# One shared feed-forward unit moved from behind the expert tiles to ahead of them, and a first load in halves

## The chip, the cores and the metric

The kernel runs on one core of one Trainium2 chip. Its time is the device time of a run in microseconds (us); the lower the better. The engines are called as the profile calls them: PE (TensorE matmuls), PEld (its weight loads), DVE (VectorE), ACT (ScalarE), POOL (GpSimd), SP (SyncE, which here only issues DMAs and waits). A name with a q behind it (SPq, POOLq) is the engine's own queue.

## The reference

The input x has 8 batches of 512 tokens of 128 floats. The whole is one transformer block, all in float32:

```python
xn = layernorm(x)
# attention without a softmax: q, k, v each from a two-layer network with an exact gelu
q, k, v = mlp_q(xn), mlp_k(xn), mlp_v(xn)
scores = (q @ k.T) / sqrt(128 * 256) * tril(ones)
attention = layernorm(scores @ v) * ln_w + ln_b
# feed-forward: one shared expert for every token, and 2 of 12 routed experts
geglu = lambda h: a * gelu(g)          # a, g = the two halves of h
ys = geglu(xn @ Ws1 + bs1) @ Ws2 + bs2          # shared, hidden size 256
w = softmax over the two largest of (xn @ Wr + br) / 1.5, else 0
yr = sum over e of w[e] * (geglu(xn @ We1[e] + be1[e]) @ We2[e] + be2[e])   # hidden size 384
out = x + attention + ys + yr
```

## The kernel before

Each engine has its own program, written out by hand, and the programs meet in semaphores. The order of work in an engine is the order of its lines. The stages are:

- **Load and normalise.** SP loads x in five groups (`load_x`, L300: batches 0, 1, 2-3, 4-5, 6-7; the semaphores are `x_in[g]`), and constants and weights between them. DVE takes the statistics of a group (`a_stats`, L648), the moments and the shift (`a_shifts`), POOL the root (`a_root`), DVE and ACT normalise two tiles of a batch each, and PE transposes. Float32 operands are split into a high and a low part, and a product takes three matmuls (`split_mm`, L1159).
- **The network for q, k, v.** 24 items, three for each batch. `hidden` is the first layer on PE, `gelu` is ACT, `second` (L1223) the second layer on PE. Beside it the router chooses two experts for each token (DVE) and counts the places (`ranks` on PE, after items 0, 4, 10, 15 and 22). POOL scatters every token's row into the region of its expert in memory, with one indirect DMA for each 128 rows (`push`, L400).
- **Shared units.** The shared expert is done by batches: one unit is `shared_up(b, 0)`, `shared_up(b, 1)` and `shared_down(b)` on PE (L1272, L1289), `shared_gate` on ACT and `shared_product` on DVE. `add_shared(b)` on DVE adds the result to `x_all`, where the output is summed. `AHEAD = 4` (L69) says how the eight units are spread: units 0 to 2 stand between the network and the attention, unit 3 is put in at the end of the attention, the first half of unit 4 stands ahead of the first tile, and its second half and units 5 to 7 stand behind the last tile.
- **Attention**, eight batches: `diag`, `keys`, `states`, `attend` on PE, with masks and sums on DVE.
- **Expert tiles.** 43 tiles of 256 rows. SP loads each tile's rows and its expert's weights (L339, L331), PE transposes the rows and makes three slices up (`expert_up`, lines L1160 to L1162 through `split_mm`) and three down (`expert_down`, L1385), ACT and DVE work between, ACT weighs the rows, and POOL scatters them to the tensor `result` in memory, two indirect DMAs for each tile (`scatter_rows`, L412).
- **The end.** When the tiles that hold rows have landed, SP loads the results of batches 2, 3 and 0 (both choices) and the first choice of batches 4, 1, 5, 6, 7 (`LOADS`, `ADDING_LOADS`, L369 to L372). POOL, behind its last scatter, loads the second choice of those five with DMAs that add to what lies in SBUF (L438 to L441; each waits for the first choice of its batch). DVE adds all to `x_all` (`add_choice` L1114, `add_both` L1126, `add_shared` L906, `add_last` L1119, in the order of L1131 to L1153), and SP stores a batch when the count `x_add` says that it is summed (`SUMMED`, `HALF_SUMMED`, L373 to L378). Batch 7 is last, and is stored in halves.

PE's program has no other way through: what stands behind the last tile on PE starts when that tile's last product is issued.

Of the kernel before, what the change touches and what calls it, by code (L numbers as in the profile page):

```python
# [20 lines left out]
P = 128  # L21
BATCH, SEQ, D = 8, 512, 128
TOKENS = BATCH * SEQ
TPB = SEQ // P
TILES = TOKENS // P
E, TOP = 12, 2
HS, HR = 2 * D, 3 * D
CS, CR = HS // P, HR // P
# [29 lines left out]
ITEMS = 3 * BATCH  # L58
# [7 lines left out]
UP_BANKS = (4, 5, 6, 7)  # L66


AHEAD = 4  # L69
PAIRS = ((6, 7), (0, 1), (4, 5))  # L70
SETS = ((0, 1, 2, 3), (4, 5, 6, 7))
STATS_AT = {1: 7}
# [6 lines left out]
BIAS_AT = {j + 2: b for j, b in SCALE_AT.items()}  # L79

EARLIER = AHEAD + 2 * BATCH
SUMMED = {2: EARLIER + 2, 3: EARLIER + 5, 0: EARLIER + 7, 4: EARLIER + 8, 1: EARLIER + 10, 5: EARLIER + 11, 6: EARLIER + 13}
HALF_SUMMED = (EARLIER + 15, EARLIER + 16)

DOWN_FREE = {6: EARLIER + 4, 7: EARLIER + 9}


LOADS = (2, 3, 0)
# [37 lines left out]
def block_kernel(nc, x, first_consts, route_consts, last_consts, bias_cols, bias_rows, w1, w2, ws1, ws2, expert1, expert2,  # L126
# [6 lines left out]
    x_tiled = x.rearrange("b (t p) d -> p (b t) d", p=P)  # L133
# [8 lines left out]
    with ctx:  # L142
# [3 lines left out]
        def sem(name):  # L146
            return ctx.enter_context(nc.semaphore(name))

        def sems(*names):
            return [sem(n) for n in names]  # L150

        x_all = sb("x_all", [P, TILES, D])
        xT_hi, xT_lo = sb("xT_hi", [P, TOKENS], fp32r), sb("xT_lo", [P, TOKENS], fp32r)
# [15 lines left out]
        ws1_hi, ws1_lo = sb("ws1_hi", [P, 2 * HS], fp32r), sb("ws1_lo", [P, 2 * HS], fp32r)  # L169
# [50 lines left out]
        first_in, route_in, last_in, cols_in, rows_in, w1_in, w2_in, shared_in = sems(  # L220
            "first_in", "route_in", "last_in", "cols_in", "rows_in", "w1_in", "w2_in", "shared_in")
        x_in = [sem(f"x_in{g}") for g in range(len(GROUPS))]
        a_two = [sem(f"a_two{g}") for g in range(len(GROUPS))]
        set_up, numbered, cast, w1_high, w1_low, ws1_high, ws1_low, q_bias, ln_bias = sems(
            "set_up", "numbered", "cast", "w1_high", "w1_low", "ws1_high", "ws1_low", "q_bias", "ln_bias")
        a_stat, a_step, a_var, a_rstd, a_shift = sems("a_stat", "a_step", "a_var", "a_rstd", "a_shift")
        a_xn, a_xn_act, a_tr, a_st, a_hi, a_lo, a_lg = sems(
            "a_xn", "a_xn_act", "a_tr", "a_st", "a_hi", "a_lo", "a_lg")
# [18 lines left out]
        def batch(ap, b):  # L247
            return ap[:, b * TPB:(b + 1) * TPB, :]

        def half(ap, n):  # L250
            return ap[:, n * TPB // 2:(n + 1) * TPB // 2, :]

        def tiles_of(g):
            b, n = GROUPS[g]
# [6 lines left out]
        def shared_banks(b, c):  # L261

            if b < AHEAD - 1:
                return bank[4 + c], bank[c]
            if b == AHEAD - 1:
                return bank[4 + 2 * c], bank[5 + 2 * c]
            if (b, c) == (AHEAD, 0):
                return bank[0], bank[1]
            return bank[4 + c], bank[6 + c]
# [29 lines left out]
        def _(sp):  # L299
            def load_x(g):  # L300
                sp.dma_start(x_all[:, tiles_of(g), :], x_tiled[:, tiles_of(g), :]).then_inc(x_in[g], 16)

            load_x(0)
            sp.dma_start(cst1[:, :], first_consts).then_inc(first_in, 16)
            load_x(1)
            sp.dma_start(w1_sb[:, :, :], w1.rearrange("n p d -> p n d")).then_inc(w1_in, 16)
# [135 lines left out]

        @block.scalar
        def _(act):
            act.wait_ge(set_up, 5)
            nc.scalar.activation(table_in[:, :], half_neg[:, 0:1], ACT.Gelu)

# [48 lines left out]
            for m in range(ITEMS):  # L496
                b, n = m // 3, m % 3
# [115 lines left out]
        def _(dve):  # L613
# [34 lines left out]
            def a_stats(g):  # L648
                at = tiles_of(g)
                dve.wait_ge(x_in[g], 16)  # L650
                for t in range(at.start, at.stop):
                    last = nc.vector.bn_stats(stats[:, t, :], x_all[:, t, :])
                last.then_inc(a_stat, 1)

# [228 lines left out]
            def shared_product(b, c):  # L883
                n = CS * b + c
                dve.wait_ge(d_a, n + 1)
                dve.wait_ge(d_gate, n + 1)
                if b >= 2 and c == 0:
                    dve.wait_ge(d_y, b - 1)
                nc.vector.scalar_tensor_tensor(shared_act[:, b % 2, c, :], shared_banks(b, c)[1][:, :], bcol[:, B_S1 + c:B_S1 + c + 1],
                                               gate_sb[:, c, :], ALU.add, ALU.mult).then_inc(d_act, 1)  # L890
# [15 lines left out]
            def add_shared(b):  # L906
                dve.wait_ge(d_y, b + 1)
                dve.wait_ge(x_add, last_add[b])
                added(b, nc.vector.tensor_tensor(batch(x_all, b), batch(x_all, b),
                                                 down_bank(b)[:, :].rearrange("p (t d) -> p t d", d=D), ALU.add))  # L910
# [218 lines left out]
                added(b, nc.vector.tensor_tensor(batch(x_all, b), batch(x_all, b), y_in_sb[b][:, 0, :, :], ALU.add))  # L1129

            add_choice(2, 0)  # L1131
            shared_product(4, 1)
            add_choice(2, 1)
            shared_product(5, 0)
            add_choice(3, 0)
            shared_product(5, 1)
            add_shared(4)
            add_choice(3, 1)
            add_choice(0, 0)
            shared_product(6, 0)  # L1140
            add_choice(0, 1)
            shared_product(6, 1)
            add_both(4)
            add_shared(5)
            add_both(1)
            shared_product(7, 0)
            add_both(5)
            shared_product(7, 1)
            add_shared(6)
            add_both(6)  # L1150
            add_both(7)
# [4 lines left out]
        def _(pe):  # L1156
            mm = nc.tensor.matmul

            def split_mm(dst, w_high, w_low, x_high, x_low):  # L1159
                mm(dst, w_high, x_high, start=True, stop=False)  # L1160
                mm(dst, w_high, x_low, start=False, stop=False)  # L1161
                return mm(dst, w_low, x_high, start=False, stop=True)  # L1162
# [28 lines left out]
            def ranks(g):  # L1191

                n = GROUPS[g][1] * TPB
                pe.wait_ge(r_cum, g + 1)
                to = bank[6 + g % 2]
                mm(to[:, 0:E * n], before16[:, :], marks[g][:, :, 1:n + 1], start=True, stop=False)
                last = mm(to[:, 0:E * n], ones16[:, :], cum[g][:, :, 0:n], start=False, stop=True)
                if g == LAST:
                    last = mm(to[:, EG:EG + E], ones16[:, :], cum[g][:, :, n], start=True, stop=True)
                last.then_inc(r_rank, 1)  # L1200
# [22 lines left out]
            def second(m):  # L1223
                n, u = m % 3, m % 2
                pe.wait_ge(b_gelu, m + 1)
                if m >= 2:
                    if (m - 2) % 3 == 2:
                        pe.wait_ge(b_v, (m - 2) // 3 + 1)
                    else:
                        pe.wait_ge(b_evac, evacuated(m - 2))  # L1230
                if n < 2:
                    mm(bank[2 + u][:, :], w2_sb[:, n, :], h_sb[:, u, :], start=True, stop=True).then_inc(b_o, 1)  # L1232
                else:
                    for t in range(TPB):
                        last = mm(bank[2 + u][:, t * D:(t + 1) * D], h_sb[:, u, t * P:(t + 1) * P], w2_sb[:, n, :], start=True, stop=True)  # L1235
                    last.then_inc(b_o, 1)

            pe.wait_ge(first_in, 16)
            transposes(0)
            warm()  # L1240
# [8 lines left out]
            for m in range(ITEMS):  # L1249
                b, n = m // 3, m % 3  # L1250
                if m + 2 < ITEMS:
                    hidden(m + 2)
                if m == 0:
                    logits(1)
                if m == 0:
                    pe.wait_ge(cast, 1)
                    ranks(0)
                second(m)
                if m == 10:
                    ranks(2)  # L1260
                if n == 1 and b + 2 < BATCH:
                    transposes(b + 2)
                if n == 0 and 1 <= b < BATCH - 1:
                    logits(b + 1)
                if m == 4:
                    ranks(1)
                elif m == 15:
                    ranks(3)
                elif m == 22:
                    ranks(4)  # L1270

            def shared_up(b, c):  # L1272
                n = CS * b + c
                gate, to = shared_banks(b, c)
                at = slice(b * SEQ, (b + 1) * SEQ)
                if b and b != AHEAD - 1:
                    pe.wait_ge(d_gate, n - CS + 1)
                cols = slice(HS + c * P, HS + (c + 1) * P)
                split_mm(gate[:, :], ws1_hi[:, cols], ws1_lo[:, cols], xT_hi[:, at], xT_lo[:, at]).then_inc(d_g, 1)
                if b == AHEAD - 1:  # L1280
                    pe.wait_ge(c_out, BATCH - 2 + c)
                elif (b, c) == (AHEAD, 0):
                    pe.wait_ge(c_out, BATCH)
                elif b:
                    pe.wait_ge(d_act, n - CS + 1)
                cols = slice(c * P, (c + 1) * P)
                split_mm(to[:, :], ws1_hi[:, cols], ws1_lo[:, cols], xT_hi[:, at], xT_lo[:, at]).then_inc(d_a, 1)

            def shared_down(b):  # L1289
                pe.wait_ge(d_act, CS * (b + 1))  # L1290
# [49 lines left out]
                        last = mm(to, tile(qT_all, b, i), state[b % 2][:, (i - 1) * P:i * P], start=False, stop=True)  # L1340
                last.then_inc(c_o, 1)

            pe.wait_ge(ws1_low, 1)
            pe.wait_ge(a_hi, BATCH)
            for b in range(AHEAD - 1):
                for c in range(CS):
                    shared_up(b, c)
                if b:
                    shared_down(b - 1)
            pe.wait_ge(r_counted, 2)  # L1350
# [118 lines left out]
```

## Time and profile before

| | |
|---|---|
| time of the runs | 291.29 us median of 3 (290.45 to 291.59) |
| the profiled execution: its own time | 291.03 us |
| its span, from first to last instruction | 288.9 us |
| what lies around the span | 2.13 us |
| PE busy | 281.6 us (97%) |
| DVE, ACT, POOL busy | 234.7, 203.5, 165.6 us |
| granted TensorE clock | full in every slice |
| last tile's last product to the end of the span | from 267.8 to 288.9 us |

The profile is of one execution. Busy PE is not PE at its peak, since matmuls overlap and their ends are modelled; the chain of work that ended last tells more, as it says at each step which instruction released the next. A DMA has three times: when its queue took it (the row of the queue), how long it took from there to its landing (the rows of DMA issues), and who waited for it.

### The profile page before, as it was taken

What the parts mean: (1) busy time and instruction counts of PE and PEld (TensorE: products, weight loads), DVE (VectorE), ACT (ScalarE), POOL (GpSimd) and SP (SyncE); (2) the same over time, 40 slices, a digit from 0 to 9 for tenths busy, and PEclk for the clock granted to TensorE, in tenths of its full rate; (3) what the DMA queues carried; (4) which work ended last, traced back from release to release, by engine and by line L of the source; (5) the groups of instructions that cost most, each with busy time, mean ns of one, the idle gap of its engine ahead of it and who ended that gap; (6) DMA issues with size and microseconds to landing.
All of it is one profiled execution on the core that took longest, in us unless ns stands there. A gap on an engine that the chain in (4) does not pass through costs nothing.

```text
span 288.9 us, 7004 instructions
## 1 busy us (share of the span) xinstructions
PE 281.6 (97%) x2211; PEld 264.0 (91%) x2211; DVE 234.7 (81%) x704; ACT 203.5 (70%) x447; POOL 165.6 (57%) x171
## 2 busy tenths in 40 slices
PE   8999999999999999999999999999999999999994
PEld 8777777689999999999999999999999999999883
DVE  4999995775676849887989898888989898976694
ACT  3697788651223447899999999999998998886330
POOL 3357777777777503677655555555555555555830
PEclk9999999999999999999999999999999999999999
DMA  6925654115459340587787877788787887757898
GB/s 204 301 80 167 198 186 131 48 58 168 144 177 349 113 112 3 146 280 234 267 252 252 248 257 256 240 274 254 246 251 231 252 269 253 240 189 253 277 196 231
DMA packets 40628, 59.85 MB, mean 207 GB/s; under 512 B 5456, under 2 KB 24528, under 8 KB 40368
## 3 DMA queue, kind: packets, MB, share of 16 engines
q1 hardware_dynamic: 35072, 48.13, 54.7%
q0 software_dynamic: 5520, 11.28, 12.2%
q8 instruction: 17, 0.28, 0.4%
q14 instruction: 19, 0.16, 0.2%
HBM read 45.24 MB, written 15.17 MB: 209 GB/s over the span
## 4 chain that ended last, share of the span: by engine, by line
PE 91%; DVE 4%; ACT 1%; DMA 1%; issue 1%; POOL 0%; DVEq 0%; POOLq 0%
PE bank L1385 20%; PE bank L1160 13%; PE bank L1161 13%; PE bank L1162 13%; PE bank L1232 5%; PE bank L1304 4%; PE bank L1360 3%; PE bank L1338 3%; PE bank L1235 3%; PE bank L1315 2%; PE bank L1209 2%; PE bank L1188 2%; PE bank L1340 2%; PE bank L1210 2%; PE bank L1217 2%; PE bank L1329 2%
## 5 line engine op out<-in xcount | busy, mean ns | idle before, releaser
L415 POOL DMA_INDIRECT result<-h_sb,wide x86 | 85.7, 997 | 66.7 <-ACT h_sb L573 52.4
L1160 PE MATMUL bank<-parts_hi,xT_hi 128*128 128x256 f32 x258 | 83.0, 322 | 0.2 <-DVE parts_lo L1048 0.2
L1385 PE MATMUL bank<-down,wide 128*128 128x128 f32 x516 | 78.4, 275 | 0.0
L409 POOL DMA_INDIRECT slot_x<-wide,slot x64 | 62.7, 980 | 21.6 <-issue 19.2
L567 ACT ACTIVATE gate_sb<-bank,down 128x256 f32<-128x256 f32 x129 | 61.3, 475 | 19.2 <-PE bank L1162 18.1
L1162 PE MATMUL bank<-parts_hi,xT_lo 128*128 128x256 f32 x258 | 72.8, 282 | 0.0
L1161 PE MATMUL bank<-parts_lo,xT_hi 128*128 128x256 f32 x258 | 72.6, 281 | 0.0
L1385 PEld LDWEIGHTS bank<-down,wide 128*128 128x128 f32 x516 | 68.2, 191 | 0.3 <-DVE wide L1054 0.2
L1054 DVE SCALAR_TENSOR_TENSOR wide<-bank,down,gate_sb 128x256 f32<-128x256 f32 x129 | 61.5, 477 | 3.5 <-ACT gate_sb L567 1.8
L1160 PEld LDWEIGHTS bank<-parts_hi,xT_hi 128*128 128x128 f32 x258 | 49.2, 191 | 0.6 <-DVE parts_lo L1048 0.6
L1161 PEld LDWEIGHTS bank<-parts_lo,xT_hi 128*128 128x128 f32 x258 | 49.1, 190 | 0.0
L1162 PEld LDWEIGHTS bank<-parts_hi,xT_lo 128*128 128x128 f32 x258 | 48.7, 189 | 0.0
L1043 DVE TENSOR_TENSOR xT_lo<-up,xT_hi 128x768 fp32r<-128x768 f32 x43 | 41.0, 953 | 0.0
L554 ACT ACTIVATE xT_hi<-up 128x768 fp32r<-128x768 f32 x43 | 36.0, 837 | 0.0
L1062 DVE TENSOR_TENSOR h_sb<-bank,down 128x256 f32<-128x256 f32 x43 | 18.3, 425 | 16.8 <-PE bank L1385 16.7
L573 ACT ACTIVATE h_sb<-h_sb,wide 128x128 f32<-128x128 f32 x86 | 29.7, 400 | 1.6 <-DVE h_sb L1062 1.6
L524 ACT ACTIVATE gate_sb<-bank,bcol 128x512 f32<-128x512 f32 x16 | 11.0, 689 | 15.6 <-PE bank L1162 15.6
L468 ACT ACTIVATE h_sb<-bank,bcol 128x512 f32<-128x512 f32 x24 | 16.5, 687 | 6.8 <-PE bank L1232 6.4
L1048 DVE TENSOR_TENSOR parts_lo<-bank,parts_hi 128x256 fp32r<-128x256 f32 x43 | 17.8, 413 | 2.4 <-ACT parts_hi L558 2.4
L558 ACT ACTIVATE parts_hi<-bank 128x256 fp32r<-128x256 f32 x43 | 16.2, 377 | 1.4 <-PE bank L1360 1.4
L1360 PE MATMUL bank<-cst,wide 128*128 128x128 f32 x86 | 16.4, 272 | 0.0
L1232 PE MATMUL bank<-h_sb,w_sb 128*128 128x512 f32 x32 | 16.3, 597 | 0.0
(134 smaller groups left out, 482.1 us busy)
## 6 DMA issues: line engine op xcount, KB each, us to landing
up<-in_expert SPq DMA_DIRECT2D x43, 384.0 KB, 3.4
down<-in_expert SPq DMA_DIRECT2D x43, 259.0 KB, 4.1
wide<-slot_x SPq DMA_DIRECT2D x43, 132.0 KB, 3.2
out<-x_all SPq DMA_DIRECT2D x7, 256.0 KB, 5.5
slot_x<-in_pads SPq DMA_DIRECT2D x12, 132.0 KB
x_all<-in_x SPq DMA_DIRECT2D x3, 512.0 KB, 6.1
wide<-wide SPq DMA_DIRECT2D x3, 512.0 KB, 3.9
kT_all<-result SPq DMA_DIRECT2D x3, 512.0 KB, 5.1
```

The source lines that it names most:

```text
L409: nc.gpsimd.indirect_dma_start(slot_x, bass.IndirectOffsetOnAxis(ap=slot[:, k, t:t + 1], axis=0), wide[k][:, t, :], None).then_inc(pushed[ ...
L415: nc.gpsimd.indirect_dma_start(result, bass.IndirectOffsetOnAxis(ap=xs_sb[j % ROW_RING][:, s, D:D + 1].bitcast(u32), axis=0), ys_sb[:, j % ...
L554: nc.scalar.activation(e1_hi[j % 2], e1_sb[k][:, :], ACT.Copy).then_inc(e_whi, 1)
L567: nc.scalar.activation(egate[:, m % 4, :], bank[UP_BANKS[m % 4]][:, 0:SLOTS], ACT.Gelu, bias=e2_sb[j % WEIGHT_RING][:, CR + c:CR + c + 1]) ...
L573: nc.scalar.activation(ys_sb[:, j % RESULT_RING, n, :], ys_sb[:, j % RESULT_RING, n, :], ACT.Copy, scale=xs_sb[j % ROW_RING][:, n, D + 1:D ...
L1043: nc.vector.tensor_tensor(e1_lo[j % 2], e1_sb[j % WEIGHT_RING][:, :], e1_hi[j % 2].bitcast(fp32), ALU.subtract).then_inc(e_lo, 1)
L1054: nc.vector.scalar_tensor_tensor(eact[:, j % 2, c, :], bank[UP_BANKS[m % 4]][:, SLOTS:2 * SLOTS], e2_sb[j % WEIGHT_RING][:, c:c + 1], egat ...
L1160: mm(dst, w_high, x_high, start=True, stop=False)
L1161: mm(dst, w_high, x_low, start=False, stop=False)
L1162: return mm(dst, w_low, x_high, start=False, stop=True)
L1232: mm(bank[2 + u][:, :], w2_sb[:, n, :], h_sb[:, u, :], start=True, stop=True).then_inc(b_o, 1)
L1385: last = mm(bank[u][:, s * D:(s + 1) * D], eact[:, u, c, s * P:(s + 1) * P], e2_sb[j % WEIGHT_RING][:, W_DOWN + c * D:W_DOWN + (c + 1) * D ...
```

## The change

Three edits in one:

1. `AHEAD` becomes 5. Units 0 to 3 stand between network and attention, unit 4 at the end of the attention, the first half of unit 5 ahead of the first tile; behind the last tile stand the second half of unit 5 and units 6 and 7. DVE's order at the end, the counts at which SP stores, and one wait of PE (`DOWN_FREE`) are fitted to that.
2. The first half of unit 0, `shared_up(0, 0)`, is issued on PE ahead of `second(23)`, the last product of the network, with its two waits (`ws1_low`, `a_hi`).
3. The first batch of x is loaded by two DMAs of two tiles each: the first half from SP as before, the second half from ACT, as the first line of ACT's program. DVE waits for the second half (`x_half`) between the second and the third of its four statistics.

```diff
-AHEAD = 4
+AHEAD = 5
...
-SUMMED = {2: EARLIER + 2, 3: EARLIER + 5, 0: EARLIER + 7, 4: EARLIER + 8, 1: EARLIER + 10, 5: EARLIER + 11, 6: EARLIER + 13}
-HALF_SUMMED = (EARLIER + 15, EARLIER + 16)
-
-DOWN_FREE = {6: EARLIER + 4, 7: EARLIER + 9}
+SUMMED = {2: EARLIER + 2, 3: EARLIER + 5, 0: EARLIER + 7, 4: EARLIER + 8, 1: EARLIER + 9, 5: EARLIER + 10, 6: EARLIER + 12}
+HALF_SUMMED = (EARLIER + 14, EARLIER + 15)
+
+DOWN_FREE = {7: EARLIER + 4}
...
-            load_x(0)
+            sp.dma_start(half(x_all, 0, TPB), half(x_tiled, 0, TPB)).then_inc(x_in[0], 16)
...
         def _(act):
+            nc.scalar.dma_start(half(x_all, 1, TPB), half(x_tiled, 1, TPB)).then_inc(x_half, 16)
             act.wait_ge(set_up, 5)
...
                 for t in range(at.start, at.stop):
+                    if t == TPB // 2:
+                        dve.wait_ge(x_half, 16)
                     last = nc.vector.bn_stats(stats[:, t, :], x_all[:, t, :])
...
             add_choice(2, 0)
-            shared_product(4, 1)
+            shared_product(5, 1)
             add_choice(2, 1)
-            shared_product(5, 0)
+            shared_product(6, 0)
             add_choice(3, 0)
-            shared_product(5, 1)
-            add_shared(4)
+            shared_product(6, 1)
+            add_shared(5)
             add_choice(3, 1)
             add_choice(0, 0)
-            shared_product(6, 0)
+            shared_product(7, 0)
             add_choice(0, 1)
-            shared_product(6, 1)
+            shared_product(7, 1)
             add_both(4)
-            add_shared(5)
             add_both(1)
-            shared_product(7, 0)
             add_both(5)
-            shared_product(7, 1)
             add_shared(6)
             add_both(6)
             add_both(7)
...
+                if m == ITEMS - 1:
+                    pe.wait_ge(ws1_low, 1)
+                    pe.wait_ge(a_hi, BATCH)
+                    shared_up(0, 0)
                 second(m)
...
-            pe.wait_ge(ws1_low, 1)
-            pe.wait_ge(a_hi, BATCH)
             for b in range(AHEAD - 1):
                 for c in range(CS):
-                    shared_up(b, c)
+                    if b or c:
+                        shared_up(b, c)
```

The definition of `shared_up` moves up in the file unchanged, and `half` gets the number of tiles as an argument.

## Rows read from the trace of the kernel before

**Rows 1.** The page: busy us of each engine, share of the span, instructions.

```profile
PE 281.6 (97%) x2211; PEld 264.0 (91%) x2211; DVE 234.7 (81%) x704; ACT 203.5 (70%) x447; POOL 165.6 (57%) x171
```

**Rows 2.** Busy us by stretch; then granted clock, DMA share, GB/s.

```profile
60.00:80.00 20.00, 20.00 (x146) 18.62 (x146) 12.50 (x25) 6.21 (x10) 15.35 (x16) 1.00 0.44 130
...
112.00:267.80 155.80, 155.78 (x1343) 155.29 (x1342) 135.44 (x292) 135.91 (x322) 89.32 (x85) 1.00 0.76 240
267.80:284.50 16.70, 16.70 (x107) 14.86 (x105) 13.76 (x22) 5.42 (x9) 8.14 (x9) 1.00 0.99 245
```

**Rows 3.** Chain of work, the end: start us, us, what.

```profile
267.81 0.24 PE bank L1160
...
280.99 1.80 PE bank L1304 x16
282.81 0.70 DVE x_all L909
...
284.21 0.69 DVE x_all L1129
```

**Rows 4.** Chain of work between network and attention.

```profile
64.78 1.78 PE bank L1304 x16
...
69.30 1.78 PE bank L1304 x16
```

**Rows 5.** Instructions in time, POOL: start us, us, engine, line.

```profile
272.24 1.00 POOL L440 DMA_DIRECT2D v_all<-result  x1
...
274.56 2.30 POOL L440 DMA_DIRECT2D v_all<-result  x1
```

**Rows 6.** DMA issue of the last adding load: KB, us to landing.

```profile
v_all<-result POOLq DMA_DIRECT2D x1, 256.0 KB, 9.3
```

**Rows 7.** DMA queues from 274.2 to 283.8: packets, MB, share of 16 engines.

```profile
q0 software_dynamic: 706, 1.28, 78.3%
q1 hardware_dynamic: 1641, 0.82, 29.6%
```

**Rows 8.** Waits from 265 to 289: us in total, times, longest.

```profile
DVE x_all L1129 <- DMA v_all<-result: 0.2, 1, 0.2
```

**Rows 9.** Instructions in time, SP and PE at the first tile.

```profile
101.08 5.84 SPq L343 DMA_DIRECT2D wide<-slot_x  x6
...
105.97 0.38 PE L1360 MATMUL bank<-cst,wide 128*128 128x128 f32 x2
```

**Rows 10.** Instructions in time, PE at the last product of the network.

```profile
57.57 0.19 PE L1199 MATMUL bank<-cum,ones 128*128 128x12 f16 x1
...
58.14 1.16 PE L1235 MATMUL bank<-w_sb,h_sb 128*128 128x128 f32 x8 [0.38 <-ACT h_sb L468]
```

**Rows 11.** Instructions in time, DVE there.

```profile
59.33 0.69 DVE L725 TENSOR_TENSOR v_all<-bank,brow 128x512 f32<-128x512 f32 x1
60.86 0.75 DVE L889 SCALAR_TENSOR_TENSOR shared_act<-bank,bcol,gate_sb 128x512 f32<-128x512 f32 x1 [0.83 <-ACT gate_sb L524]
```

**Rows 12.** Chain of work, the start.

```profile
0.73 2.81 DMA x_all<-in_x
```

**Rows 13.** Instructions in time, the start.

```profile
0.72 1.28 ACT L446 ACT_TABLE_LOAD   x1 [0.72 <-PEq L1463]
...
1.11 0.16 POOL L389 MEMSET marks<- 128x60 f16 x1
...
3.64 0.87 DVE L652 BATCH_NORM_STATS2 stats<-x_all 128x6 f32<-128x128 f32 x4 [3.64 <-DMA x_all<-in_x]
...
6.63 0.16 DVE L665 SCALAR_TENSOR_TENSOR shift<-mean,rstd 128x4 f32<-128x4 f32 x1 [0.44 <-POOL rstd L398]
...
8.46 1.64 DVE L652 BATCH_NORM_STATS2 stats<-x_all 128x6 f32<-128x128 f32 x8
```

**Rows 14.** DMA issues of the stores after 283.9: KB, median us to landing.

```profile
out<-x_all SPq DMA_DIRECT2D x1, 256.0 KB, 2.8
out<-x_all SPq DMA_DIRECT2D x2, 128.0 KB, 2.3
```

More of the change, by code:

```diff
@@ L222, in block_kernel @@
         x_in = [sem(f"x_in{g}") for g in range(len(GROUPS))]
+        x_half = sem("x_half")
         a_two = [sem(f"a_two{g}") for g in range(len(GROUPS))]
@@ L248, in batch, with half @@
             return ap[:, b * TPB:(b + 1) * TPB, :]
-        def half(ap, n):
-            return ap[:, n * TPB // 2:(n + 1) * TPB // 2, :]
+        def half(ap, n, tiles=TPB):
+            return ap[:, n * tiles // 2:(n + 1) * tiles // 2, :]
         def tiles_of(g):
@@ L1236, in second, with shared_up @@
                     last.then_inc(b_o, 1)
+            def shared_up(b, c):
+                n = CS * b + c
+                gate, to = shared_banks(b, c)
+                at = slice(b * SEQ, (b + 1) * SEQ)
+                if b and b != AHEAD - 1:
+                    pe.wait_ge(d_gate, n - CS + 1)
+                cols = slice(HS + c * P, HS + (c + 1) * P)
+                split_mm(gate[:, :], ws1_hi[:, cols], ws1_lo[:, cols], xT_hi[:, at], xT_lo[:, at]).then_inc(d_g, 1)
+                if b == AHEAD - 1:
+                    pe.wait_ge(c_out, BATCH - 2 + c)
+                elif (b, c) == (AHEAD, 0):
+                    pe.wait_ge(c_out, BATCH)
+                elif b:
+                    pe.wait_ge(d_act, n - CS + 1)
+                cols = slice(c * P, (c + 1) * P)
+                split_mm(to[:, :], ws1_hi[:, cols], ws1_lo[:, cols], xT_hi[:, at], xT_lo[:, at]).then_inc(d_a, 1)
             pe.wait_ge(first_in, 16)
@@ L1270, in _ @@
                     ranks(4)
[L1272 to L1287, printed above, removed]
             def shared_down(b):
```

## The prediction, written before the changed kernel was run

> **What bounds the kernel now.** I read the page first. It shows PE busy for 97% of the span [rows 1], so a change that leaves PE's work alone can win only at PE's gaps and at the two ends. The table of stretches comes next, to see whether that holds in every stage: it does from the first shared unit to the last tile, and behind the tiles as well, but there the DMA engines stand at 0.99 too [rows 2]. That is the one stretch in which two resources are full, and the change works on it. So I then read the chain of work from the last tile on. It names PE down to 282.79 (280.99 + 1.80), then DVE's last additions [rows 3]. By that view, and by the view of waits, where DVE stood still for 0.2 us in all for one of POOL's adding loads [rows 8], the end belongs to PE.
>
> The landings say that it belongs to DMA almost as much. POOL's five adding loads are taken from 272.24 to 274.56 [rows 5]; the last took 9.3 us to land [rows 6], so it was there at 274.56 + 9.3 = 283.86. DVE added it at 284.21 [rows 3]: a slack of 0.35 us, against 4.52 us of PE work that the change takes out of this stretch. While these loads were under way, the software queue that carries them took 78.3% of the engines' time and SP's stores 29.6% [rows 7], more than all of it together. The reader should see here that a wait of 0.2 us is no proof of spare room: PE and DMA arrive together.
>
> I call T the moment at which the first product behind the tiles takes the chain, 267.81 [rows 3]. The last adding load lands at T + 16.05 and is added at T + 16.40. The rest, to the end of the span, is 288.9 - 284.21 = 4.69 us.
>
> **Edit 1, a unit moved: ahead of the tiles.** PE's time for one whole unit is the distance of two downs, 69.30 - 64.78 = 4.52 us [rows 4]. Ahead of the tiles it is added in full, as PE has no gap there that it could fill: PE was busy for 20.00 of 20.00 us from 60 to 80 [rows 2]. DVE and ACT had 12.50 and 6.21 busy us in that stretch [rows 2]; the unit adds two shared products and one addition to DVE and two gates to ACT, and both keep room. SP's waits there are for counts and rows that get ready at the same absolute time, so nothing queued on SP or POOL gets later by itself. Could the moved unit cover a wait for POOL's scatter of the rows? SP issues the first tile's rows at 101.08, and PE transposes them at 105.97 [rows 9], right behind the unit ahead of it, and waits for nothing: 4.9 us of cover were enough, and more brings nothing. The attention and the tiles keep their order. From 112 to 267.8 PE was busy for 155.78 of 155.80 us [rows 2], so each us that the first tile starts later is a us that the last tile ends later. Cost: +4.52 us on T.
>
> **Edit 1, behind the tiles.** Three things hang on the end of the tiles, not on the clock. SP's loads of the results wait for the tiles' rows to land. POOL's adding loads stand in its queue behind its last scatter. They then take their 11.6 us (272.24 to 283.86) on full DMA engines. All three move with T. PE's share shrinks: it ended at 282.79 + 1.79 for the last down, T + 16.8, and now ends at T + 12.3. DVE, too, is ahead: its last product and the additions of units 5 and 6 no longer stand between the adding loads. So the end follows from the last landing: added at T + 16.05 in place of T + 16.40, a gain of 0.35 us. What could shift this landing is one store. Batch 6's is now issued before the last load lands, where it was issued behind it. Stores took 29.6% of 9.6 us for 0.82 MB [rows 7], that is 3.5 us for a MB, or 0.9 us for the 0.26 MB of one batch. Bounds: from 0.35 won to 0.55 lost. I take 0.30 won: batch 6's own load lands only some 1.5 us before the last (78.3% of 9.6 us for five), and 0.7 us of that is its addition on DVE, so its store has little time to get in the way. The stores of batch 7 at the end took 2.3 us for a half with the rest still queued, and a whole batch 2.8 [rows 14]; I leave that tail as it is.
>
> **Edit 2, half a unit ahead of the last product.** PE has its last `ranks` product at 57.57 and waits for ACT's gelu until 58.14, of which 0.38 us is empty [rows 10]. The half unit is 1.4 us of PE work whose weights and x parts are long ready, so it fills that gap. It delays the last product by about 1.0 us and with it DVE's last addition of v, at 59.33 before. That ends near 60.9, just when DVE took its first shared product (60.86, 0.75 us long) [rows 11], done at 61.6. PE needs that product behind the half unit, the last product, the second half and one gate: 57.76 + 1.37 + 0.9 + 1.37 + 0.69 = 62.1 (a half is (4.52 - 1.78) / 2 [rows 4]). So no new wait. Value: 0.38 us won; bounds 0 and 0.38.
>
> **Edit 3, halves.** The load was taken at 0.73 and took 2.81 us [rows 12]; DVE's four statistics start at 3.64 and take 0.87 [rows 13]. If the first half landed like a half of a store, after 2.3 us [rows 14], two statistics would be done when the second half lands at about 3.54, and the group would end 0.41 us sooner. If both land together when the whole did, nothing is won. What follows has room for it: POOL's root starts at once, and DVE waits 0.44 us for it at 6.63 [rows 13]. From there to PE's first full stretch the chain runs over DVE and ACT. Both halves share the 16 engines and their sum is the same bytes, so I take the middle, 0.20 us won. SP's queue has as many DMAs as before; ACT pays one issue, while it has nothing else to do but wait for the first weights.
>
> The rule that bears on it is in the Trainium skill, DMA: Bandwidth & Descriptors, under Issuing engines are not separate DMA queues: DMAs from several engines run on the same 16 engines, and issuing from two saves only the time of issue. By that rule the halves land no sooner than the whole, and the sum would be 294.9 in place of 294.7. No run here shows it yet, since ACT issued no DMA in the kernel before.
>
> **The sum**, against the profiled run's own 291.03 (span 288.9 and 2.13 around it): 291.03 + 4.52 - 0.38 - 0.20 - 0.30 = 294.67, so 294.7 us. The median of the three runs is 0.26 above the profiled run, within their own scatter of 1.1 us; I add nothing for it.
>
> **The rivals.**
>
> *PE still sets the end (faster).* Mechanism: the last adding load lands as early as PE's shorter stretch needs it. Place: POOL's queue at L440 and the additions at L1129. It decides from a landing at T + 16.40 - 4.52 = T + 11.9 on, 4.2 us sooner than now. PE's total is unchanged, so only edits 2 and 3 count: 291.03 - 0.58 = 290.5, and somewhat less as DVE's additions pile up less behind PE. For it: the chain and the waits name PE [rows 3, 8]. Against it: five loads took 78.3% of 9.6 us, 1.5 us of all engines each [rows 7], and nothing in the edit makes them cheaper or starts them sooner after the last tile. 13 in 100.
>
> *The stores give way.* If the adding loads had the engines to themselves while they run, up to 29.6% of 9.6 = 2.8 us of stores [rows 7] would be out of their way: 294.67 - 2.8 = 291.9, which is no change. Against it: DVE's order keeps the stores of batches 3, 0, 4, 1 and 5 where they were after T. 9 in 100.
>
> *The second half comes late (slower still).* The edit doesn't do what it says if ACT's table load stays ahead of the new DMA. That load runs from 0.72 to 2.00 [rows 13]. The second half would then be issued at 2.00 in place of 0.73 and land 2.3 to 2.8 us later [rows 14], at 4.3 to 4.8; two statistics of 0.44 us follow, and the group ends 0.2 to 0.8 us later than at 4.51. With 0.5 in place of the 0.20 won: 295.4. For it: the table load starts at 0.72, before POOL's set-up at 1.11 [rows 13] for which ACT's first line waits, so it isn't bound to its place in the text. 16 in 100.
>
> The Trainium skill, ScalarE: Activation LUTs, under Step-by-step: what each stage is for, says that the compiler places such a load right ahead of the ACTIVATE that needs it. By that rule the DMA goes first and this rival falls; the trace before can't tell, as nothing stands ahead of it.
>
> *The forecast*, 294.7, has the rest: 62 in 100. Its own range is 293.9 to 295.9.
>
> **How the numbers follow.** About 0.5% is what a measurement of this kernel can tell from no change: 1.46 us, so from 289.8 to 292.7 is the same. Forecast and late half are slower (78 in 100), the stores' case is the same (9), the first rival is faster (13). The range of 8 in 10 takes in the forecast with its bounds, the late half, and the upper edge of the stores' case, where part of the 2.8 us comes back: 292.3 to 296.0. All of the first rival and most of the stores' case are left out, some 20 in 100.
>
> **What the profile of the changed kernel would show.** Step by step: first transposes and last tile's product later by 4.52 - 0.58, about 3.9 us (last tile at about 271.7); PE finished 12.3 us behind it; DVE waiting for an adding load at L1129, more than once and for some 2 to 4 us in all, where it was 0.2; the chain at the end over DMA in place of PE; the last adding load landing 16 us after T. The statistics of batch 0 would end near 4.3 if the halves work, near 5 if the table load is ahead. The gap ahead of the last product gone. The prediction is wrong if the last adding load lands sooner than 13 us after the last tile, or if PE has gaps ahead of the tiles that I took as full: busy PE is modelled, and a stretch at 20.00 of 20.00 may hide some.

## The result, and the profile after

The changed kernel takes 295.44 us (median of 4 runs, 295.05 to 295.80), the kernel before, measured beside it, 291.44 us (median of 4, 290.45 to 291.76). The ratio is 1.0132, with a 95% interval from 1.0107 to 1.0157: slower by 4.0 us. The profiled execution took 295.8 us, with a span of 293.6; its span is 4.7 us above that of [rows 1]'s run, so it shows a little more than the median does.

The page of the changed kernel says that PE does the same work in a longer span (busy us, share, instructions):

```profile
PE 281.4 (96%) x2211; PEld 263.6 (90%) x2211; DVE 234.7 (80%) x704; ACT 203.5 (69%) x447; POOL 165.6 (56%) x171
```

The table of stretches answers to [rows 2]; the last two stretches are the part behind the tiles, cut just ahead of the point where PE has finished:

```profile
60.00:80.00 20.00, 20.00 (x137) 18.29 (x137) 12.53 (x22) 5.67 (x9) 15.12 (x17) 1.00 0.45 132
112.00:271.88 159.88, 159.69 (x1375) 158.99 (x1374) 139.57 (x301) 139.86 (x330) 89.18 (x85) 1.00 0.74 233
271.88:284.10 12.22, 12.22 (x81) 10.99 (x79) 8.95 (x15) 4.04 (x7) 8.37 (x9) 1.00 0.93 236
284.10:293.60 9.50, 0.25 (x3) 0.06 (x1) 3.96 (x7) 0.00 (x0) 0.00 (x0) 0.72 0.85 220
```

PE is full up to 284.1 and then has 0.25 busy us in 9.5. PE's last row in time, the downs of units 6 and 7, stands here for the kernel before and then for the changed one:

```profile
280.82 3.73 PE L1304 MATMUL bank<-ws_sb,shared_act 128*128 128x128 f32 x32
...
280.62 3.73 PE L1309 MATMUL bank<-ws_sb,shared_act 128*128 128x128 f32 x32
```

So PE ends at 284.35, 12.5 us behind the first product of this stretch (foreseen: 12.3 from T, which the chain puts 0.24 us later than the instructions in time do). Before, it ended at 284.55 with the span's end at 288.9. PE now ends 9.2 us ahead of the end where it was 4.3: it has been freed, and something else has not. The granted clock can't be that: it is 1.00 until PE has finished, and the 0.72 of the last stretch falls on a time in which PE has next to nothing to do. The chain of work from the last tile's scatters on (start us, us, what) says which:

```profile
275.58 0.96 POOL result L416
276.54 1.01 POOLq L142
277.55 0.93 POOL kT_all L441
278.48 0.38 POOL v_all L441
278.87 9.72 DMA v_all<-result
...
288.61 0.70 DVE x_all L1133
```

In [rows 3] a down of PE, that of unit 6, stood there. Now the chain runs over the last tile's scatter, the queue of POOL's adding loads and the last of their landings, 278.87 + 9.72 = 288.59. The view of waits answers to [rows 8] (us in total, times, longest):

```profile
DVE x_all L1133 <- DMA v_all<-result: 2.1, 3, 0.9
DVE x_all L1133 <- DMA kT_all<-result: 1.4, 1, 1.4
```

DVE waits 3.5 us for adding loads, where it was 0.2. Its instructions in time show the four waits in turn, each with its idle us at the end of the row:

```profile
283.85 0.69 DVE L1133 TENSOR_TENSOR x_all<-x_all,kT_all 128x512 f32<-128x512 f32 x1 [1.36 <-DMA kT_all<-result]
285.44 0.69 DVE L1133 TENSOR_TENSOR x_all<-x_all,v_all 128x512 f32<-128x512 f32 x1 [0.89 <-DMA v_all<-result]
...
287.02 0.69 DVE L1133 TENSOR_TENSOR x_all<-x_all,v_all 128x512 f32<-128x512 f32 x1 [0.29 <-DMA v_all<-result]
288.61 0.69 DVE L1133 TENSOR_TENSOR x_all<-x_all,v_all 128x512 f32<-128x512 f32 x1 [0.91 <-DMA v_all<-result]
```

The additions start 1.59, 1.58 and 1.59 us apart. That is the beat of the adding loads, one batch of 256 KB each, and DVE needs only 0.7 us for one. (In experiment 1 the same four additions start 1.45, 1.99 and 1.57 us apart.)

**Where the 4.7 us of the span come from.** The chain starts a row at another point of the pipeline than the instructions in time do, so I compare the latter in both kernels. First the kernel before:

```profile
267.57 0.48 PE L1160 MATMUL bank<-xT_hi,ws_hi 128*128 128x512 f32 x1
```

and the changed one, with POOL's first adding load below it:

```profile
271.88 0.48 PE L1161 MATMUL bank<-xT_hi,ws_hi 128*128 128x512 f32 x1
...
276.55 1.00 POOL L441 DMA_DIRECT2D v_all<-result  x1
```

- The first product behind the tiles is 4.31 us later (271.88 - 267.57), and the first adding load too (276.55 against 272.24 in [rows 5]). The whole shift is there before the attention starts: its first product went from 70.92 to 75.23.
- From the first adding load to the last landing it took 12.04 us (288.59 - 276.55), where it was 11.62.
- From the first product behind the tiles to the end of the span it took 21.72 us (293.6 - 271.88), before 21.33 (288.9 - 267.57). So one unit less on PE there won nothing; in this execution the end even came 0.39 us later.

**The gap ahead of the last product** is gone. These are PE's instructions in time, to be held against [rows 10]:

```profile
57.89 0.19 PE L1200 MATMUL bank<-cum,ones 128*128 128x12 f16 x1
57.92 0.47 PE L1161 MATMUL bank<-xT_hi,ws_hi 128*128 128x512 f32 x1
...
59.39 1.05 PE L1236 MATMUL bank<-w_sb,h_sb 128*128 128x128 f32 x8
```

The half unit starts 0.03 us behind `ranks`, where 0.57 us lay from one start to the next. PE came here 0.32 us later than before (57.89 against 57.57) and reached unit 2's ups 0.21 us sooner (66.11 against 66.32), so the half unit won about 0.54 us.

**The start.** These rows are ACT's first issue, ACT's table load and DVE's first and third statistics, to be held against [rows 13]:

```profile
0.72 0.47 ACTq L446 DMA_DIRECT2D x_all<-in_x  x1
1.23 1.28 ACT L448 ACT_TABLE_LOAD   x1 [1.23 <-PEq L1467]
...
3.31 0.87 DVE L656 BATCH_NORM_STATS2 stats<-x_all 128x6 f32<-128x128 f32 x4 [3.31 <-DMA x_all<-in_x]
...
8.80 1.65 DVE L656 BATCH_NORM_STATS2 stats<-x_all 128x6 f32<-128x128 f32 x8 [0.58 <-DMA x_all<-in_x]
```

The DMA went ahead of the table load, and the first statistics began 0.33 us sooner. But the third group's began 0.34 us later (8.80 against 8.46) and waited for its load, and PE's first full stretch of the network began at 12.99 in place of 12.64.

### The profile page after: what moved, and what is told of

It reads as the page before. It is cut to its first block, busy times and chain, and to the rows that moved or that the text cites. A ratio compares the mean times of both kernels' runs of the same rounds, so it can differ in the third digit from the quotient of the medians.

```text
span 293.6 us, 7005 instructions
## 1 busy us (share of the span) xinstructions
PE 281.4 (96%) x2211; PEld 263.6 (90%) x2211; DVE 234.7 (80%) x704; ACT 203.5 (69%) x447; POOL 165.6 (56%) x171
## 4 chain that ended last, share of the span: by engine, by line
PE 86%; DMA 5%; DVE 3%; POOL 2%; ACT 1%; issue 1%; SPq 1%; POOLq 0%; DVEq 0%
PE bank L1389 19%; PE bank L1161 12%; PE bank L1162 12%; PE bank L1163 12%; PE bank L1233 5%; DMA v_all<-result 3%; PE bank L1364 3%; PE bank L1309 3%; PE bank L1343 3%; PE bank L1236 2%; PE bank L1320 2%; PE bank L1210 2%; DMA x_all<-in_x 2%; PE bank L1189 2%; PE bank L1345 2%; PE bank L1218 2%
## 5 line engine op out<-in xcount | busy, mean ns | idle before, releaser
L1066 DVE TENSOR_TENSOR h_sb<-bank,down 128x256 f32<-128x256 f32 x43 | 18.3, 425 | 16.8 <-PE bank L1389 16.7
L423 POOL TENSOR_TENSOR rstd<-var_eps,half_neg 128x16 f32<-128x16 f32 x2 | 7.2, 3580 | 17.8 <-DVE var_eps L643 17.7
```

## The experiments

**1. The unit alone.** Edit 1 with the order, the counts and `DOWN_FREE` that belong to it, no fill, no halves.

```diff
-AHEAD = 4
+AHEAD = 5
```

> The kernel before with edit 1 alone: one unit from behind the tiles to ahead of them, whole first load, nothing ahead of the network's last product. DMA theory (the end hangs on the adding loads, which hang on the last tile): last tile 4.5 us later, end 4.5 - 0.3 = 4.2 us later than before, up to 4.9 if the landings slip as in the changed kernel; ratio 1.014 to 1.017. Rival (PE sets the end): ratio 1.000, since PE's work is the same. Rival that the loss of the whole change comes from the new start and not from the unit: ratio under 1.003.

295.99 us, the kernel before 291.48; ratio 1.0167 (1.0145 to 1.0190). The unit alone costs 4.5 us, as much as PE needs for it, and the stretch behind the tiles gives nothing back. The chain and the wait:

```profile
279.19 9.35 DMA v_all<-result
288.56 0.70 DVE x_all L1130
```

```profile
DVE x_all L1130 <- DMA v_all<-result: 2.3, 3, 0.9
```

Its first product behind the tiles is at 272.21, so its end is 21.19 us behind it (span 293.4), 0.14 less than before. That is all that came of the 0.30 foreseen. The ratio lies where the expectation had it for adding loads, and outside both rivals.

**2 to 4. Fill, halves, and both, but with the tiles' rows loaded one tile later.** These were meant to have edit 2, edit 3, and both of them at `AHEAD = 4`. In writing them `ROWS_AHEAD`, a constant that counts how many tiles ahead SP loads the rows, was lowered with `AHEAD`. So they don't test what their expectations speak of.

```diff
-ROWS_AHEAD = 5
+ROWS_AHEAD = 4
```

> The kernel before with edit 2 alone: half a unit ahead of the network's last product. All of PE's work moves ahead by the filled gap, and so do the last tile and the adding loads: 0.4 to 0.55 us faster, ratio 0.998 to 0.9987. Rival (the later last product and later v addition cost a new wait in DVE or PE): ratio 1.000 or above.

> The kernel before with edit 3 alone: first batch in halves from SP and ACT. In the changed kernel the first statistics began 0.33 us sooner, but the third load of x landed 0.5 us later and PE's first full stretch began 0.35 us later. If that belongs to the edit: 0.3 us slower, ratio 1.001, with the third load landing near 8.8 again. If it was chance of one run: 0.2 us faster, ratio 0.999, third load near 8.2.

> The changed kernel with edit 1 undone: edits 2 and 3 alone. Sum of the two: about 0.2 us faster than before if the start costs 0.3, 0.7 faster if it gains 0.2. Against the changed kernel it tells the price of the unit in the other order: DMA theory 4.2 to 4.9 us faster than the changed kernel; PE theory: no difference.

296.99, 297.06 and 295.79 us; ratios 1.0174 (1.0145 to 1.0204), 1.0183 (1.0155 to 1.0211) and 1.0147 (1.0119 to 1.0174). They tell nothing of the edits, but they measure the cover of another wait, that of PE for a tile's rows. In the first of them PE's transposes wait for rows (view of waits, then two of the chain's steps):

```profile
PE bank L1364 <- DMA wide<-slot_x: 4.3, 9, 0.8
```

```profile
125.40 4.61 DMA wide<-slot_x
...
140.87 4.62 DMA wide<-slot_x
```

A load of rows, in this chain 4.6 us long, becomes a link again and again once it is issued one tile later. Set against experiment 5, the same kernel with rows five ahead, that costs 6.2 us (296.99 - 290.84). PE's "busy for 155.78 of 155.80 us" [rows 2] rests on this cover.

**5 and 6. The fill alone, and the halves alone,** now with `ROWS_AHEAD` as it was. First the fill:

```diff
+                if m == ITEMS - 1:
+                    ...
+                    shared_up(0, 0)
                 second(m)
```

> The kernel before with edit 2 alone, rows of the tiles loaded five ahead as in both kernels (the three runs before this one had them four ahead, which made PE wait for rows). All of PE's work moves ahead by the filled gap, and with it the last tile and the adding loads: 0.4 to 0.55 us faster than before, ratio 0.998 to 0.9987. Rival (the later last product costs a new wait): ratio 1.000 or above.

290.84 us (12 runs), the kernel before 291.30; ratio 0.9977 (0.9958 to 0.9996). Edit 2 wins 0.46 us by the medians, with no new wait at the last product; the interval reaches from 0.1 to 1.2 us.

The halves:

```diff
-            load_x(0)
+            sp.dma_start(half(x_all, 0, TPB), ...).then_inc(x_in[0], 16)
...
+            nc.scalar.dma_start(half(x_all, 1, TPB), ...).then_inc(x_half, 16)
```

> The kernel before with edit 3 alone, rows five ahead. If the late third load of x (landed 0.57 us later in the changed kernel, PE 0.35 us later at its first full stretch) belongs to the edit: 0.3 us slower, ratio 1.001. If it was chance of one run: 0.2 us faster, ratio 0.999.

291.50 us (12 runs) against the same 291.30; ratio 1.0000 (0.9985 to 1.0014). No gain shows, though the interval, 0.4 us to either side, doesn't rule out the 0.20 foreseen. The first statistics do start sooner, at 3.30, and x is normalised sooner, at 7.38 (ACT's last part) in place of 7.71. The chain of this kernel shows who hides that:

```profile
1.39 6.93 PE bank L1170 x80
8.32 0.46 PE bank L1182 x4
```

The 80 products on zeros with which PE begins (L1170, `warm`) end at 8.32, and the transposes stand behind them. The same 80 products took 6.60 us in the kernel before, 6.31 in the changed one, 7.19 in experiment 5 and 5.93 in experiment 1. Their pace changes on the way, at a moment that differs from one execution to the next: from 4.5 to 6.5 PE has 40 of them in experiment 1 and 22 in experiment 5, with a granted clock of 1.00 in both. Where they are long, an earlier x waits for PE. Where they are short, as in the changed kernel, the transposes start sooner (7.53 in place of 7.85), and the third load of x can be the next to be late. That load is not late because of the halves, as the chain of experiment 5, which has none, shows:

```profile
2.81 5.95 DMA x_all<-in_x
8.78 1.65 DVE stats L653 x8
```

So there are three arrivals close together: batch 0, PE's first 80 products, and the third load. The halves make one of them earlier. PE's first full stretch of the network began between 12.19 and 12.99 in the profiled executions with halves and between 12.48 and 12.96 in those without; what the halves may win is smaller than this scatter. All this is read from the profiled executions; no kernel with fewer of those products was run.

**7. Three units ahead,** edit 1 in the other direction (order and counts fitted).

```diff
-AHEAD = 4
+AHEAD = 3
```

> The kernel before with the unit moved the other way: AHEAD = 3, five units behind the tiles, DVE's order fitted. DMA theory: behind the tiles PE sets the end there (PE until T + 21.3, adding loads landed at T + 16), and ahead of them the cover runs short: the first rows were issued at 101.08 and needed at 105.97, now at 101.45, so PE waits 2 to 3 us for them. Total: 4.5 earlier, 2 to 3 waiting, 4.5 more PE work behind: 1.5 to 3 us slower than before, ratio 1.005 to 1.010, with a wait of PE for the rows at the first tile. Rival (a unit costs its 4.5 us ahead of the tiles and nothing is gained back behind, whatever the number): 4.5 us faster. Rival (all places cost the same): ratio 1.000.

293.20 us (12 runs, 291.35 to 293.57) against 291.30; ratio 1.0053 (1.0033 to 1.0073), which is 1.9 us slower by the medians and within what was expected. The profile, whose execution was the shortest, 291.35, shows the first tile's rows late:

```profile
103.23 0.44 PE L1363 MATMUL bank<-cst,wide 128*128 128x128 f32 x2 [1.82 <-DMA wide<-slot_x]
```

Of the 4.5 us that the first tile could have come sooner, 1.8 go into this wait, and 2.7 are left (103.23 against 105.97 in [rows 9]). Behind the tiles PE then has four and a half units to do and ends the chain itself. Eight of the twelve runs took 293.1 to 293.6, with a mean granted clock of 0.994, and four 291.3 to 291.8, with 0.999 or 1.000. The profile is of one of the four and doesn't explain the eight; that stays open. Of the three values four is the best: with three, PE waits ahead of the tiles and has more to do behind them than the adding loads can hide; with five, the unit that was hidden behind them is paid for in full ahead of the tiles.

**8. Plain loads for three of the five.** The changed kernel, but the second choices of batches 5, 6 and 7 are loaded beside the first ones and added by DVE (three additions more; DVE's order and the counts fitted).

```diff
+                if b in PLAIN_LOADS:
+                    nc.gpsimd.dma_start(y_in_sb[b][:, 1, :, :], result_tiled[:, 1, ...]).then_inc(y_both[b], 16)
+                    continue
```

> The changed kernel with the last three of POOL's five adding loads (batches 5, 6, 7) as plain loads into free room, taken from the same place in POOL's queue, and DVE adding both choices of them (three more additions of 0.69 us, two of them in time in which DVE waited). Adding loads cost 1.5 us of all 16 engines each by the trace before; a plain one of the same size about 0.7. DMA theory: last landing 2 to 2.5 us sooner, the kernel 1.5 to 2.5 us faster than the changed one, ratio to before 1.005 to 1.009. Rival (the landing is set by POOL's issue, not by the engines' time): no gain, ratio 1.014. Rival (the end is PE's or DVE's): slower than the changed kernel by up to 0.7 us.

293.78 us; ratio 1.0073 (1.0046 to 1.0100), 1.7 us below the changed kernel. DVE waits once, for batch 1's adding load, and then adds without a pause that a DMA causes:

```profile
284.53 0.69 DVE L1137 TENSOR_TENSOR x_all<-x_all,kT_all 128x512 f32<-128x512 f32 x1 [0.95 <-DMA kT_all<-result]
285.14 0.69 DVE L1125 TENSOR_TENSOR x_all<-x_all,v_all 128x512 f32<-128x512 f32 x1
...
287.13 1.29 DVE L1142 TENSOR_TENSOR x_all<-x_all,v_all 128x512 f32<-128x512 f32 x2
```

The same bytes in plain loads come sooner, and the bound passes to batch 1's adding load and, behind it, to the work that DVE has taken over. The gain rules out that POOL's issue alone sets the landing.

**9 and 10. No adding loads at all,** in the changed kernel and in the same with edit 1 undone. Both leave the second choice of batches 4, 1, 5, 6 and 7 out of the output.

```diff
-            for b in ADDING_LOADS:
-                pool.wait_ge(y_in[b], 16)
-                nc.gpsimd.dma_start(..., accum_op=ALU.add).then_inc(y_both[b], 16)
...
-                dve.wait_ge(y_both[b], 16)
+                dve.wait_ge(y_in[b], 16)
```

> The changed kernel without POOL's five adding loads: the second choice of batches 4, 1, 5, 6 and 7 is left out of the sum, DVE's additions wait for the first choice alone. DMA theory: the end then belongs to PE again, T + 12.3, and the kernel loses all that the unit cost: 290 to 291 us, and within 0.5 us of the same kernel with the unit behind the tiles (next run). Rival (the unit costs its time for another reason than these loads, such as a slower stretch of tiles): stays near 295.

> The same leaving out, with edit 1 undone (four units behind the tiles, edits 2 and 3 kept). PE set most of the end before, so little is gained: 290 to 291 us. DMA theory: within 0.5 us of the run before. Rival: 4 us or more faster than the run before.

291.44 us, ratio 1.0002 (0.9982 to 1.0023), and 290.44, ratio 0.9968 (0.9952 to 0.9984); the kernel before took 291.42. Without the adding loads the changed kernel is 4.0 us faster, although its tiles end about as late as with them (271.35 against 271.88). With edit 1 undone the same loads are worth only 0.1 us, less than the scatter (290.53 in experiment 11 against 290.44). So edit 1 costs 1.0 us without them, in place of 4.9. That is the link between the moved unit and the end. The 1.0 us that remains was not foreseen in this size. In experiment 9 DVE's own additions are late; here its instructions in time, none of which waits:

```profile
281.28 0.68 DVE L1129 TENSOR_TENSOR x_all<-x_all,v_all 128x512 f32<-128x512 f32 x1
...
283.08 0.68 DVE L909 TENSOR_TENSOR x_all<-x_all,bank 128x512 f32<-128x512 f32 x1
283.86 1.29 DVE L1129 TENSOR_TENSOR x_all<-x_all,v_all 128x512 f32<-128x512 f32 x2
```

In experiment 10 PE still sets the end, with the down of unit 6 ahead of this row:

```profile
282.40 0.69 DVE L909 TENSOR_TENSOR x_all<-x_all,bank 128x512 f32<-128x512 f32 x1 [0.92 <-PE bank L1308]
```

**11. Edit 1 undone in the changed kernel,** edits 2 and 3 kept.

```diff
-AHEAD = 5
+AHEAD = 4
```

> The changed kernel with edit 1 undone, nothing left out. From the single edits (0.5 us won by the half unit, nothing by the halves): 290.9 us, ratio 0.998, and 4.5 us faster than the changed kernel. If the edits help or hurt each other, it differs by over 0.5 us.

290.53 us, ratio 0.9979 (0.9960 to 0.9997), so 4.9 us below the changed kernel and 0.2% below the kernel before. With experiment 5 it is the fastest of the kernels that compute everything; the two differ by less than either's scatter.

**12. Stores held back,** to test whether the stores slow the adding loads. In the changed kernel no store but batch 2's is issued before most of the additions are done.

```diff
-SUMMED = {2: EARLIER + 2, 3: EARLIER + 5, 0: EARLIER + 7, 4: EARLIER + 8, 1: EARLIER + 9, 5: EARLIER + 10, 6: EARLIER + 12}
+SUMMED = {2: EARLIER + 2, 3: EARLIER + 13, 0: EARLIER + 13, 4: EARLIER + 13, 1: EARLIER + 13, 5: EARLIER + 13, 6: EARLIER + 13}
```

> The changed kernel with the stores of batches 3, 0, 4, 1, 5 and 6 held back until batch 7's adding load is added, so that the adding loads have the engines to themselves. If stores share the engines with them: last adding load 2 to 2.8 us sooner after the last tile (lands at T + 13.5 to 14.5 in place of 16 to 16.5), the first DVE addition of it sooner by that; then six stores of 0.9 us or less each queue up at the end and the whole is 0 to 3 us slower than the changed kernel. Rival (the landing is set by POOL's issue alone): landing unchanged, the whole 3 to 5 us slower.

298.52 us, ratio 1.0244 (1.0210 to 1.0278); the stores now stand at the end, so that time tells nothing of the loads. The landing does. The chain:

```profile
276.07 1.00 POOL v_all L441
...
278.39 9.06 DMA v_all<-result
287.47 0.70 DVE x_all L1133
```

The adding loads took 11.38 us from the first issue to the last landing (278.39 + 9.06 - 276.07), against 12.04 in the changed kernel, 11.67 in experiment 1 and 11.62 in the kernel before: 0.2 to 0.7 us sooner, not 2 or more. The queues tell why it is so little (packets, MB, share of 16 engines). Here are the eight us that begin 2 us after the first issue, and the two us behind them, in experiment 12 (278.07 to 286.07, then to 288.07):

```profile
q0 software_dynamic: 684, 1.25, 95.9%
...
q0 software_dynamic: 19, 0.03, 8.6%
```

and the same stretches of the changed kernel (278.55 to 286.55, then to 288.55), with the stores (q1) beside the loads:

```profile
q0 software_dynamic: 665, 1.22, 88.4%
q1 hardware_dynamic: 670, 0.34, 15.8%
...
q0 software_dynamic: 38, 0.06, 15.7%
q1 hardware_dynamic: 1170, 0.58, 98.3%
```

Alone, the adding loads hold the engines for 95.9% of the eight us: they fill them by themselves. The stores that run in this time are few, 15.8%; most of the stores' share of a longer window belongs to the last two us, when the loads have almost nothing left to move. So there was little for the loads to win. This rests on one profiled execution of each kernel.

## Why the prediction was right, and where its terms were off

The forecast was 294.7 us, slower, by the adding loads; it measured 295.44. The single edits add up to it as well: 291.44 + 4.5 (experiment 1) - 0.46 (experiment 5) + 0 (experiment 6) = 295.5.

- **Unit ahead of the tiles, +4.52: right.** Experiment 1 has 4.5 us for the whole kernel; of the cover ahead of the first tile only part of the last unit was needed (1.8 us, experiment 7), the next unit covers nothing.
- **The end passes from PE to POOL's adding loads, which move with the last tile: right.** The chain and the waits (3.5 us, foreseen 2 to 4) name them, the last of the loads lands 16.7 us behind the first product (16.3 in the kernel before, by the same rows), and experiments 9 and 11 take the loss away by taking away either the loads or the unit.
- **Why the loads take 11.6 us, "on full DMA engines": right, for eight of these us.** Experiment 12 shows the loads alone at 95.9% there, with a slow start before (0.12 MB in 2 us) and a thin tail behind. What I read wrongly is the sum of 78.3% and 29.6% [rows 7], as if loads and stores pressed on each other through the whole window: the stores stand mostly at its end. That also prices the second rival, the stores giving way: 0.7 us at most, not 2.8.
- **Behind the tiles, -0.30: mis-sized.** The stretch came out 0.14 won in experiment 1 and 0.39 lost in the profiled execution of the changed kernel, 0.42 of it between the first adding load and the last landing; the bounds, 0.35 won and 0.55 lost, held. What made the loads slower by 0.42 us in that execution stays open; experiment 12 bounds what stores can do to them by 0.7, and experiment 1, with the same stores, took 11.67 in place of 12.04.
- **Half a unit as a fill, -0.38: right in mechanism, a little small.** 0.46 by the medians (interval 0.1 to 1.2), 0.54 in the trace. I counted only the idle time that the trace gave to the wait; from start to start the gap was 0.57 us.
- **Halves, -0.20: no gain shows** (ratio 1.0000, to within 0.15%, which is 0.4 us, so a gain of this size isn't ruled out). The step that didn't hold in the profiled executions is "What follows has room for it": I followed batch 0 over POOL, DVE and ACT, but not PE's 80 products on zeros, which ended just as the transposes began, nor the third load of x, whose statistics in [rows 13] started with no wait shown and so looked covered. By the rule of the Trainium skill that the prediction weighed (DMA: Bandwidth & Descriptors, Issuing engines are not separate DMA queues), issuing from two engines saves only time of issue; the prediction took from it that nothing is won, and the kernel's time agrees. In experiment 6 the first half was there 0.34 us sooner than the whole batch before (3.30 against 3.64). That it is a smaller load may be enough for that; no run issued both halves from SP, so what the second engine adds isn't shown.
- **The second half late behind ACT's table load: fell.** The DMA was issued at 0.72, the table load ran at 1.23. Its 295.4 us are nearer to the measured time than my forecast, but its mechanism isn't there. The Trainium skill (ScalarE: Activation LUTs, Step-by-step: what each stage is for) says that the table load is placed right ahead of the ACTIVATE that needs it, and the trace agrees.
- **PE still sets the end, 290.5: fell,** and experiment 9 shows that its price was too low besides: even without adding loads the changed kernel takes 291.44 us, as DVE's additions are the next to be late.

The forecast was 0.74 us too low. The three small terms summed to -0.88 us. The first two measured -0.46 and 0, and the third -0.14 in experiment 1, which explains 0.3 of it; with the third as the changed kernel's own profile has it, +0.39, it would be 0.8. Another 0.4 is the base: the profiled execution of the kernel before took 291.03 us, the median beside the changed kernel 291.44, and I had added nothing for that. These parts are of the size of the scatter between runs, so that the forecast came this close is in part luck; that the kernel gets slower, by about the whole unit, is not.

## What to carry to other kernels

Behind a serial stretch, work can be free because a DMA chain that starts at the stretch's end takes as long as that work does; moved ahead of the stretch, the same work costs its full length. A wait of 0.2 us in a profile can then be the mark of two chains that arrive together, so compare landing times against the engine's end before taking work from it. For an early load, follow every party that the next product needs, fixed-length warm-up work on PE among them, and test a shared resource by removing one user. A busy share over a long window hides when each user was there: look at short stretches before you add shares up.

## What the runs showed of the hardware that I had not expected

- Five adding loads (a DMA that adds to what lies in SBUF) of 256 KB each hold 95.9% of the 16 engines for eight us with nothing beside them, and move 1.25 MB in that time (experiment 12). With stores beside them that hold 15.8%, they still move 1.22 MB (changed kernel).
- Around these eight us the same loads have a slow start and a thin tail: 0.10 to 0.12 MB in the first 2 us, 0.02 to 0.06 MB in the last (the kernel before, the changed one, experiments 1 and 12).
- Holding the stores back cost 3 us at the end and gave the loads 0.7 us at most.
- The same 80 products on zeros took between 5.89 us (experiment 4) and 7.19 (experiment 5), all at a granted clock of 1.00. From 4.5 to 6.5 PE had 40 of them in experiment 1 and 22 in experiment 5.
- ACT's table load ran at 0.72 in the kernel before, ahead of the wait for POOL's set-up at 1.11 in front of the instruction that needs it; with a DMA issue ahead of it, at 1.23.
- Loading the tiles' rows four tiles ahead in place of five costs 5.3 to 6.2 us over the 43 tiles (experiments 4, 3 and 2 against 11, 6 and 5). In experiment 2 the loads of rows that stand in the chain took 4.6 us to land.
